# Decay factors of a gated delta-rule layer: exponents from broadcast rows instead of matmuls, gate kept in PSUM

### Which function is being tuned?

```python
g = -exp(A_log) * softplus(a + dt_bias);  gc = cumsum(g) in each chunk
decay = exp(where(tril, gc[i] - gc[j], 0)) * tril
A = -((k_beta @ k.T) * decay) * strict;   Tm = inverse(I - A)
u = Tm @ v_beta;  kcd = Tm @ (k_beta * exp(gc))
attn = (q @ k.T) * decay
v_new = u - kcd @ St
out = (q * exp(gc)) @ St + attn @ v_new
St = St * exp(g_last) + (k * exp(g_last - gc)).T @ v_new
normed = core * rsqrt(mean(core**2) + eps) * norm_w * silu(z)
y = normed @ W_out.T
```

### What was edited?

The decay matmuls, their bf16 pieces, the mask on VectorE and DEC go. The cumulated rows are stored once in f32; for each unit a DMA spreads two rows over all 128 partitions (GB, double buffered), GpSimd adds a mask of 0 and -1e30 two units ahead (`gm`; for units 0 and 1 VectorE does, `gmd`), and `dec` becomes four exponentials in place, each with a bias column (AB) for its chunk and head. `x` and `att` read GB. silu of z is written back to its PSUM bank, where `nrm` reads it; SZ goes.

```diff
@@ -147,21 +144,22 @@
     def ldg(w):
         if not inside(w):
             return
-        kh, t0 = w % KH, w // KH * S
-        if w == 0:
-            sp.wait_ge(s["g3a"], 32)
-        else:
-            sp.wait_ge(s["g3w"], 96)
-        sp.wait_ge(s["decp"], 4 * w)
-        for r in range(2):
-            q.dma_start(m.GR[3 * r:3 * r + 3, r, :], dr.gcd[2 * kh + r, :, t0:t0 + S]).then_inc(s["dg"], 16)
-        q.dma_start(m.GL[6:12], dr.gad[2 * kh:2 * kh + 2, :, t0:t0 + S].rearrange("h q t -> (h q) t")).then_inc(s["dg"], 16)
+        kh, b = w % KH, w // KH
+        sp.wait_ge(s["g3a"], 16)
+        if w > 1:
+            sp.wait_ge(s["strip"], STRIP["kq", w - 2, 3] + 1)
+        q.dma_start(m.GB[w % 2][:].rearrange("p r c t -> p r (c t)"),
+                    dr.gcd[32 * b + 2 * kh:32 * b + 2 * kh + 2, :].unsqueeze(0).to_broadcast([128, 2, S])).then_inc(s["dg"], 16)
+        if w:
+            sp.wait_ge(s["tabw"], 80)
+            sp.wait_ge(s["dec"], 4 * (w - 1))
...
@@ -372,16 +368,6 @@
             ins = t.transpose(bk.strip[:, c * 128:(c + 1) * 128], m.QK[:, w % 3, (4 * h + c) * 128:(4 * h + c + 1) * 128],
                               g.ident)
         ins.then_inc(s["tpq"], 1)
-
-    def decp(w, q):
-        if not inside(w):
-            return
-        pe.wait_ge(s["strip"], STRIP["dec", w, q])
-        pe.wait_ge(s["dg"], 48 * (w + 1))
-        for c in range(2):
-            cc = slice((2 * q + c) * 128, (2 * q + c + 1) * 128)
-            ins = t.matmul(bk.strip[:, c * 256:(c + 1) * 256], m.GL[:, cc], m.GR[:, :, cc], start=True, stop=True)
-        ins.then_inc(s["decp"], 1)
 
     def kq(w, q):
...
@@ -689,27 +667,23 @@
             tpk(u + 2, 1)
             ks(u, 5)
             qs(u, 5)
-            decp(u + 2, 0)
             pj(u + 2, 2, 0)
             kq(u + 2, 0)
             vn(u, 5)
             z(u, 1)
             sup(u, 5)
-            decp(u + 2, 1)
             at(u, 5)
             ks(u, 6)
             kq(u + 2, 1)
             qs(u, 6)
             ctp(u, 1)
             pj(u + 2, 2, 1)
-            decp(u + 2, 2)
             vn(u, 6)
             op(u, 1)
             sup(u, 6)
             kq(u + 2, 2)
             at(u, 6)
...
             ins = v.scalar_tensor_tensor(m.X[w % 2][:, 4 * q + 2 * c:4 * q + 2 * c + 2, :], kk[:, c].unsqueeze(1).to_broadcast([128, 2, 128]),
-                                         m.RHO[w % 2][:, 2 * q + c:2 * q + c + 1], m.DEC[n % 2][:, 2 * c:2 * c + 2, :],
+                                         m.RHO[w % 2][:, 2 * q + c:2 * q + c + 1], m.GB[w % 2][:, :, 2 * q + c, :],
                                          ALU.mult, ALU.mult)
         ins.then_inc(s["x"], 1)
 
-    def mk(w, q):
-        if not inside(w):
-            return
-        n = 4 * w + q
-        dv.wait_ge(s["decp"], n + 1)
-        if n >= 2:
-            dv.wait_ge(s["strip"], STRIP["kq", (n - 2) // 4, (n - 2) % 4] + 1)
-        v.tensor_tensor(m.DEC[n % 2][:], by(bk.strip[:], 4), g.mask.unsqueeze(1).to_broadcast([128, 4, 128]),
-                        ALU.min).then_inc(s["strip"], 1)
+    def gmd(w, r):
+        if not inside(w):
+            return
+        dv.wait_ge(s["dg"], 16 + 32 * w)
+        v.tensor_tensor(m.GB[w % 2][:, r], m.GB[w % 2][:, r], g.mask.unsqueeze(1).to_broadcast([128, CH, 128]),
+                        ALU.add).then_inc(s["gmd"], 1)
 
     def att(w, q):
...
             ins = v.scalar_tensor_tensor(m.AT[w % 2][:, 4 * q + 2 * c:4 * q + 2 * c + 2, :], qk[:, c].unsqueeze(1).to_broadcast([128, 2, 128]),
-                                         m.RHO[w % 2][:, 2 * q + c:2 * q + c + 1], m.DEC[n % 2][:, 2 * c:2 * c + 2, :],
+                                         m.RHO[w % 2][:, 2 * q + c:2 * q + c + 1], m.GB[w % 2][:, :, 2 * q + c, :],
                                          ALU.mult, ALU.mult)
...
         for u in range(4):
-            ins = v.scalar_tensor_tensor(co[:, u, :], co[:, u, :], m.ty[:, u:u + 1], m.SZ[:, u, :], ALU.mult, ALU.mult)
+            ins = v.scalar_tensor_tensor(co[:, u, :], co[:, u, :], m.ty[:, u:u + 1], bk.out[:, u * 128:(u + 1) * 128], ALU.mult, ALU.mult)
         ins.then_inc(s["nrm"], 1)
 
...
 
     def tables():
         dv.wait_ge(s["col"], 4)
+        v.tensor_copy(m.AB[0][:], p.BT[:, 0:CH, 0:2]).then_inc(s["ab"], 1)
+        for r in range(2):
+            gmd(0, r)
+        v.tensor_copy(tab(p, ROWJ), cols(p.BT)).then_inc(s["dtab"], 1)
         for h, pb in enumerate((bk.qa, bk.out)):
             dv.wait_ge(s["glp"], h + 1)
             v.tensor_tensor(p.DL[:, 16 * h:16 * h + 16, :], pb[:].rearrange("p (t h) -> p t h", h=32),
                             p.BT[:, 16 * h:16 * h + 16, :], ALU.add).then_inc(s["dl"], 1)
-        dv.wait_ge(s["egt"], 4)
+        dv.wait_ge(s["egt"], 1)
         v.tensor_scalar(tab(p, NEG), tab(p, EG), -1.0, None, ALU.mult).then_inc(s["dtab"], 1)
 
     def loop():
+        kred(0)
         tables()
-        lm(0, 0)
...
+        if w < 2:
+            ac.wait_ge(s["tabw"], 80)
         ac.wait_ge(s["R"], CH * (w - 2) + 4 * h + 4)
         a.activation(m.V[w % 2][:, 4 * h:4 * h + 4, r, :], by(bk.strip[:], 4), ACT.Silu).then_inc(s["strip"], 1)
 
     def dec(w, q):
         if not inside(w):
             return
-        n = 4 * w + q
-        ac.wait_ge(s["strip"], STRIP["dec", w, q] + 1)
-        a.activation(m.DEC[n % 2][:], m.DEC[n % 2][:], ACT.Exp).then_inc(s["dec"], 1)
+        if w == 0:
+            ac.wait_ge(s["ab"], 1)
+        if w < 2:
+            ac.wait_ge(s["gmd"], 2 * w + 2)
+        else:
+            ac.wait_ge(s["gm"], 2 * (w - 1))
+        for c in range(2):
+            for r in range(2):
+                row = m.GB[w % 2][:, r, 2 * q + c, :]
+                ins = a.activation(row, row, ACT.Exp, bias=m.AB[w % 2][:, 2 * q + c, r:r + 1])
+        ins.then_inc(s["dec"], 1)
 
     def y1l(w):
         if not inside(w):
@@ -1235,8 +1197,7 @@
             return
         n = 4 * w + q
         ac.wait_ge(s["z"], n + 1)
-        ac.wait_ge(s["nrm"], n)
-        a.activation(m.SZ[:], by(bk.out[:], 4), ACT.Silu).then_inc(s["SZ"], 1)
+        a.activation(bk.out[:], bk.out[:], ACT.Silu).then_inc(s["SZ"], 1)
 
     def sq(w, q):
...
                          ACT.Exp).then_inc(s["egt"], 1)
+        for i in range(4):
+            dec(0, i)
         a.activation(tab(p, EGLB), cols(p.DL), ACT.Exp).then_inc(s["egt"], 1)
 
     def loop():
         tables()
-        dec(0, 0)
-        dec(0, 1)
         cv0(0, 2)
-        dec(0, 2)
-        dec(0, 3)
         cv0(0, 3)
         vev(0, 0, 0)
         vev(0, 0, 1)
...
 
+    def gm(w, r):
+        if not inside(w):
+            return
+        po.wait_ge(s["dg"], 16 + 32 * w)
+        gp.tensor_tensor(m.GB[w % 2][:, r], m.GB[w % 2][:, r], g.mask.unsqueeze(1).to_broadcast([128, CH, 128]),
+                        ALU.add).then_inc(s["gm"], 1)
+
     def vsc(w, h):
         if not inside(w):
@@ -1574,6 +1540,8 @@
             sub(u + 1, 30)
             on(u, 1)
             vsc(u + 1, 0)
+            gm(u + 3, 0)
+            gm(u + 3, 1)
             tv(u, 2)
             on(u, 2)
...
```

More of the change, by code:

```diff
@@ L8 @@
 F32 = mybir.dt.float32
-BF16 = mybir.dt.bfloat16
 I32 = mybir.dt.int32
@@ L28 @@
 MAGIC = 1597463007.0
-EG, NEG, EGLB, EGLS = range(4)
+EG, NEG, EGLB, EGLS, ROWJ = range(5)
 SUB = 62
@@ L69, in tile_count @@
     return 4 * w + t
[L73 to L76, removed]
+EARLY = (("tpq", 0, 0), ("tpq", 0, 1), ("tpk", 0, 0), ("tpk", 0, 1), ("kq", 0, 0), ("kq", 0, 1), ("kq", 0, 2),
+         ("kq", 0, 3), ("tpv", 0, 0), ("tpv", 0, 1), ("tpv", 0, 2), ("tpv", 0, 3), ("tpq", 1, 0), ("tpq", 1, 1),
+         ("tpk", 1, 0), ("tpk", 1, 1), ("kq", 1, 0), ("kq", 1, 1), ("kq", 1, 2), ("kq", 1, 3))
 TURN = (("tpv", 1, 0), ("tpv", 1, 1), ("tpv", 1, 2), ("tpv", 1, 3), ("tpq", 2, 0), ("tpq", 2, 1), ("tpk", 2, 0),
-        ("tpk", 2, 1), ("dec", 2, 0), ("kq", 2, 0), ("dec", 2, 1), ("kq", 2, 1), ("dec", 2, 2), ("kq", 2, 2),
-        ("dec", 2, 3), ("kq", 2, 3))
+        ("tpk", 2, 1), ("kq", 2, 0), ("kq", 2, 1), ("kq", 2, 2), ("kq", 2, 3))
 def strip_counts():
@@ L133, in ldz @@
             return
-        sp.wait_ge(s["tabw"], 64)
+        sp.wait_ge(s["tabw"], 80)
         sp.wait_ge(s["z"], 4 * (w - 1))
@@ L149, in ldg @@
             return
-        kh, t0 = w % KH, w // KH * S
-        if w == 0:
-            sp.wait_ge(s["g3a"], 32)
-        else:
-            sp.wait_ge(s["g3w"], 96)
-        sp.wait_ge(s["decp"], 4 * w)
-        for r in range(2):
-            q.dma_start(m.GR[3 * r:3 * r + 3, r, :], dr.gcd[2 * kh + r, :, t0:t0 + S]).then_inc(s["dg"], 16)
-        q.dma_start(m.GL[6:12], dr.gad[2 * kh:2 * kh + 2, :, t0:t0 + S].rearrange("h q t -> (h q) t")).then_inc(s["dg"], 16)
+        kh, b = w % KH, w // KH
[5 more added lines that the diff above has]
+        if w:
+            sp.wait_ge(s["tabw"], 80)
+            sp.wait_ge(s["dec"], 4 * (w - 1))
+            q.dma_start(m.AB[w % 2][:], dr.abd[kh, :, b * CH:(b + 1) * CH, :]).then_inc(s["dg"], 16)
```

(91 more changed lines are left out.)

### What does the profiler show before the change?

How to read it: one execution, slowest core, us unless ns; L and a number is a source line. 1 busy time by engine, 2 the same in 40 slices (tenths; PEclk the granted TensorE clock), 3 DMA queues, 4 the chain that set the end, 5 groups by cost and what they waited for, 6 DMA issues and landing times. The chain is left out here.

```text
span 4601.9 us, 94001 instructions
## 1 busy us (share of the span) xinstructions
PE 4346.1 (94%) x31188; PEld 3239.7 (70%) x31188; DVE 3834.6 (83%) x8326; ACT 2846.0 (62%) x5356; POOL 2695.4 (59%) x8592
## 2 busy tenths in 40 slices
PE   4799999999999999999999999999999999998798
PEld 2477777777777777777777777777777777776444
DVE  6688988889888898888988889888888888985554
ACT  3466666666666666666666666666666666664111
POOL 1566666666666666666666666666666666664000
PEclk7899999999999999999999999999999999999899
DMA  3212212122121221212121221222222122120200
GB/s 106 45 41 48 49 35 48 41 48 50 34 59 39 50 48 34 50 48 50 36 58 42 47 48 39 45 50 48 48 47 46 42 47 49 38 44 20 70 14 19
DMA packets 575837, 209.77 MB, mean 46 GB/s; under 512 B 455180, under 2 KB 539660, under 8 KB 574328
## 3 DMA queue, kind: packets, MB, share of 16 engines
q1 hardware_dynamic: 574392, 200.48, 19.4%
q0 software_dynamic: 960, 3.28, 0.3%
HBM read 155.84 MB, written 47.81 MB: 44 GB/s over the span
## 5 line engine op out<-in xcount | busy, mean ns | idle before, releaser
L740 DVE SCALAR_TENSOR_TENSOR CV<-pp,CW,CV 128x1023 f32<-128x1023 f32 (+2 forms) x768 | 980.5, 1277 | 41.4 <-ACT CV L1122 24.5
L343 PE MATMUL pp<-A,W 128*128 128x512 f32 x2048 | 963.7, 599 | 14.9 <-DVE CV L740 9.3
L1414 POOL TENSOR_TENSOR UL<-UL,TM 128x126 f32<-128x126 f32 (+22 forms) x1984 | 735.1, 370 | 155.4
L1411 POOL TENSOR_TENSOR TM<-UL,XL 128x126 f32<-128x126 f32 (+22 forms) x1984 | 706.4, 356 | 148.3 <-issue 13.6
L343 PEld LDWEIGHTS pp<-A,W 128*128 128x128 f32 x2048 | 373.5, 193 | 312.8 <-issue 293.3
L1210 ACT ACTIVATE QE<-qa,TAB 128x128 f32<-128x128 f32 x1024 | 318.3, 362 | 425.6 <-PE qa L482 425.5
L863 DVE SCALAR_TENSOR_TENSOR St<-St,TAB,kv 128x128 f32<-128x128 f32 x1024 | 308.7, 343 | 234.9 <-PE kv L501 227.1
L1221 ACT ACTIVATE VS<-qa,EB 128x128 f32<-128x128 f32 x1024 | 319.2, 364 | 292.0 <-PE qa L492 286.0
L545 PE MATMUL emit<-Wo,NTr 128*128 128x256 f32 x2048 | 487.5, 381 | 1.1 <-ACT NTr L1255 1.1
L524 PE MATMUL emit<-Wz,A 128*128 128x256 f32 x2048 | 484.9, 380 | 1.6 <-DVE A L914 1.6
L900 DVE SCALAR_TENSOR_TENSOR CO<-CO,ty,SZ 128x128 f32<-128x128 f32 x1024 | 420.4, 469 | 64.3 <-POOL ty L1398 60.6
(11 more groups left out here) (232 smaller groups left out, 9463.4 us busy)
## 6 DMA issues: line engine op xcount, KB each, us to landing
W<-wqkv SPq DMA_DIRECT2D x256, 128.0 KB, 3.7
XL<-xb SPq DMA_DIRECT2D x128, 256.0 KB, 4.1
UL<-c_u SPq DMA_DIRECT2D x64, 256.0 KB, 2.9
xb<-X SPq DMA_DIRECT2D x512, 32.0 KB, 1.6
Wz<-wz SPq DMA_DIRECT2D x64, 256.0 KB, 2.7
ub<-UL SPq DMA_DIRECT2D x128, 128.0 KB, 2.9
N<-ub SPq DMA_DIRECT2D x256, 64.0 KB, 2.2
Wo<-wo SPq DMA_DIRECT2D x64, 256.0 KB, 3.8
```

The lines of the kernel that those rows point to most:

```text
L343: ins = t.matmul(bk.pp[:, 512 * h:512 * h + 512], m.W[:, c, k, :], m.xnT[:, w // KH % 2, c, 512 * h:512 * h + 512], start=c == 0, stop=c == 1)
L740: v.scalar_tensor_tensor(m.CV[:, t, d:S], bk.pp[:, 0:S - d], m.CW[:, w % KH, t, 3 - d:4 - d], m.CV[:, t, d:S], ALU.mult, ALU.add).then_inc ...
L1411: gp.tensor_tensor(m.TM[:, 0:a, 0:b], m.UL[:, 0:a, k:k + 1].to_broadcast([128, a, b]), m.XL[:, k, k + 1:32].unsqueeze(1).to_broadcast([128 ...
L1414: gp.tensor_tensor(m.UL[:, 0:a, k + 1:32], m.UL[:, 0:a, k + 1:32], m.TM[:, 0:a, 0:b], ALU.subtract).then_inc(s["sub"], 1)
```

### How long did it take before?

| | before |
|---|---|
| median of 3 runs | 4611.72 us (4608.61 to 4614.11) |
| span of the profiled execution | 4601.9 us |
| TensorE busy | 4346.1 us, 94% |
| VectorE busy | 3834.6 us, 83% |
| ScalarE busy | 2846.0 us, 62% |
| GpSimd busy | 2695.4 us, 59% |
| DMA | 209.77 MB; the hardware queue 19.4% of 16 engines' span |
| mask on VectorE (L786), 1000 to 4000 us | 186 times, mean 692 ns |
| exponential on ScalarE (L1174), same stretch | 186 times, mean 635 ns |
| state update with PSUM operand (L863), same stretch | 748 times, mean 343 ns |
| GpSimd product of 128 x 1024 (L1439), same stretch | 93 times, mean 1893 ns |

### What was expected?

TensorE, busy for 94% of the span, was taken to bound the loop. 4612 - 99 - 10 gave about 4503; with a little back from VectorE and a little lost to ScalarE, 4500 us, range 4435 to 4570.

### Did it help?

The kernel now needs 1.7% less time.

The changed kernel takes 4532.48 us (median of 4 runs, 4530.01 to 4533.44) against 4612.91 us (4608.61 to 4615.93): a ratio of 0.9827, interval 0.9813 to 0.9841, 80 us or 1.7% faster. Measured once more beside the experiments it took 4526.29 us against 4604.57 us, ratio 0.9829 (0.9813 to 0.9846).

The account below looks back on a forecast made before the run.

Parts of the forecast that it names:

- the largest term: Decay matmuls taken off TensorE, the engine said to set the pace: 256 groups at 0.39 us, 99 us saved.
- That shortens waits rather than adding to the sum.: VectorE loses the mask (0.69 us four times a unit), its normalising product falls from 470 to 343 ns; neither counted as saving.
- ScalarE's price: Four exponentials of 128 columns replace one of 0.635 us: about 0.6 us more a group, only a little of it lost.
- The way to a slower kernel that the prediction named: Longer exponentials push the state chain's evictions on ScalarE: 154 us against 99 saved, some 4665 us; chance of slower 0.07.
- The start: Before the loop, ten passes that split rows into pieces go: an estimated 10 us saved.
- GpSimd's masks: Two added masks of about 1.9 us a unit on GpSimd, beside TensorE, at a place where GpSimd idled 3.69 us.

### Why the time was met and the sum was not

The forecast was 4500 us with a range of 4435 to 4570 us; 4532 us lies within it, with 80 us gained where 113 us were expected. That it lies in the range is in part luck: the largest term, the 99 us of the matmuls, came to about half when they were put back, and the 46 us that made up for it stood in no term of the sum.

**The main cause of the gain is the gate kept in PSUM.** With that part alone the old kernel took 4560.3 us against 4605.9 us: 46 of the 80 us. The normalising product on VectorE had read CO and SZ, both in SBUF. Its instructions come in groups of four, one group for each quarter of a unit (two of its eight chunks). In quarter 1 a group started while GpSimd scaled V for 1.89 us, and took 1.96 us instead of 1.12; a single instruction, about 340 ns otherwise, lasted up to 1886 ns. In the traced unit TensorE waited 0.64 us for the group before its transposes. With one operand in PSUM no instruction took over 350 ns. That GpSimd was the reason, and not the place of the operand as such, is shown by the other cut: with silu in SBUF and GpSimd's scaling cut to 8 columns the kernel took 4563.3 us against 4604.6 us. In that kernel the groups of two other quarters still took 2.00 and 1.71 us, beside short GpSimd products, and cost nothing that the time shows. The Trainium skill (SBUF — State Buffer, "Who interferes with whom") says that a VectorE instruction with two SBUF inputs contends with a GpSimd instruction that reads SBUF, and that one with at most one SBUF input, outside the two-port modes, does not. These traces agree: 1886 ns at most with two, 350 ns with one.

**The step that failed here: "That shortens waits rather than adding to the sum."** The prediction saw that this product would come from 470 to 343 ns (it came to exactly that) and left it out of the sum. The row that contradicts this was in the trace: TensorE's own matmul queue idled for it once a unit, 0.64 us in the traced one, and 41.9 us over the whole span (4.3 us of it in one wait of the last unit). The mean hid where the delay fell: groups in three of the four quarters were slow (1.99, 1.96 and 1.69 us against 1.13), and only the one of quarter 1, beside V's scaling, held TensorE up.

**The step that failed in the main term: 256 decay groups x 0.39 us = 99 us, "all on the engine that sets the pace".** With two matmuls of the old shape put back into the changed kernel at the four old places of 62 units, it took 4576.5 us: about 50 us more, and not the 97 us of 248 groups. The first two groups of a unit lie in a stretch whose end is set by ScalarE and VectorE (norm reduction, exponentials, X, AT, state update): counted from the same transpose of K in a unit, the state product of chunk 6 starts at 9.30 us before the change and at 9.32 us after it. Taking the groups away turned their time into a wait of 0.66 us. VectorE gained nothing there either: the mask it lost (0.69 us) became a wait of 0.71 us for ScalarE's squares, ahead of the norm reduction. A high busy share hid that such a chain runs close beside TensorE there.

**ScalarE's price was sized rightly and placed wrongly.** Four exponentials were said to cost 0.6 us more than one; 1.28 us against 0.635 us is 0.65 us. Only "a little" of it was to be lost. With one exponential in place of the four the changed kernel took 4483.4 us at a ratio of 0.9732 instead of 0.9829: about 43 us, a quarter of 256 x 0.65 = 166 us. ScalarE's idle third of the span did not protect it, because X, AT and the freeing of the bank wait in line behind the exponentials at fixed places of every unit: between 1000 and 4000 us VectorE's X waited 99.8 us for the four exponentials, and 0.9 us for the one. The way to a slower kernel that the prediction named was another: the evictions of the state chain that follow on ScalarE, pushed back at 154 us. Of this little shows. In the changed kernel TensorE's matmul queue never idled for these evictions in that stretch, and its weight loads waited 9.2 us for one kind of them. The Trainium skill (ScalarE: Activation LUTs, "What ACT_TABLE_LOAD costs") gives about 280 ns plus 0.833 ns a column for an activation with a per-partition bias and an overlap of about 93 ns between neighbours; an estimate from it for four of 128 columns is 4 x 387 - 3 x 93 = 1.27 us, and the trace has 1.28 us.

**The start** was put at 10 us and gave 17: the first unit's state is cleared at 162.1 us instead of 179.0 us. The ten passes that went had taken 9.4 us on VectorE (from 60.43 us); what brought the rest was not tested.

**GpSimd's masks** take 2.36 us each (median) instead of the 1.9 us expected. A pair fills 4.68 us where 3.69 us were idle, so the next small GpSimd step starts about 0.9 us after its input. At TensorE this is nearly invisible: the transposes of quarter 2 start 0.44 us after the product ahead of them, 0.43 us before. A kernel without the masks was not run.

In short, the 46 us come from the stall that went. A unit takes 64.01 us on average before, (4170.0 - 183.5) / 63 = 63.28 us with the gate in PSUM alone and 63.13 us with the whole change, so all other parts together gave about 9 us in the loop, about what is left when the 50 us of TensorE's groups and the 43 us of ScalarE's exponentials nearly cancel. The start gave 17 us. These parts were measured around different kernels, the 50 and the 43 us each to within some 10 us (an estimate from the intervals of the ratios), and need not add up exactly; the sum of the four is 70 us against 80 us measured. What the mask taken off VectorE brought in the other quarters was not measured by itself.

### What carries over to other kernels?

Look in the timeline for long instances of a short VectorE instruction with two SBUF operands and see whether GpSimd works beside them; here, leaving one operand in PSUM removed the stall. Then see which of the instances the busy engine waits for: of three slow groups in a unit one cost 41 to 46 us in all, and the others nothing that could be seen. Before the time of removed matmuls is counted, ask at each place which engine would be ready next: where TensorE's next operand hangs on a chain of other engines, the removed time turns into a wait. A longer instruction on an engine that idles a third of the time can still cost, where its result stands ahead of a bank or an update that the busy engine needs.

### What was not expected?

- Moving VectorE's state update of chunk 5 ahead of its AT in the changed kernel gained 0.41 us at the next product and lost 0.35 us of it at the one after, with no change of the time (ratio 0.9823 against 0.9829): two waits on one chain stood behind each other.
- The same GpSimd instruction on 128 x 1024 f32 took 1893 ns as V's scaling, a product with one factor for each 256 columns, and about 2360 ns as the mask, a sum with a repeated block of 128 columns; why was not tested.
- Of the matmul groups put back into the changed kernel, the third of a unit waited 0.47 us for AT, in a place where TensorE's matmul queue had not waited before the change: the bank's turn carried about half of the 0.91 us by which the next product of the state chain came later.
